# Causal attention with a search for row maxima: the interleaving clock counts steps by their columns

## The edit

Each call of `next` on a generator does one step and returns how far the clock of its stream moves. Before, a unit (j, n) moved its stream by n + 1 in equal steps, in search and attention alike, ten for each j. Afterwards the steps of a unit move it in proportion to their columns: a search chunk by its columns over 512, a score step and a value step alike by the columns of their key tile over 512, and two closing steps by 0.3 each in the search and 1.0 each in attention. Both lists are scaled so that a j still takes ten. The two inserted steps of a search unit, for projection and maxima, come after its first and second chunk, while their weights of 0.3 stand at the end of the list. The starting counts of the streams stay.

```diff
+            def weighted(chunks, weights, unit):
+                weights = iter(weights)
+                for _ in chunks:
+                    yield next(weights) * unit
+
+            def search_weights(n):
+                for pr in range(2):
+                    for qt in range(4 * n, 4 * n + 4):
+                        for c in range(n + 1):
+                            yield min(512, (qt + 1) * 128 - c * 512) / 512
+                for _ in range(2):
+                    yield 0.3
+
+            def attention_weights(n):
+                for kt in range(4 * n + 4):
+                    w = 512 - max(0, (kt - 4 * n) * 128)
+                    for pr in range(2):
+                        yield w / 512
+                        if pr == 1 and kt:
+                            yield w / 512
+                yield 1.0
+                yield 1.0
+
+            SEARCHED, ATTENDED = (10 / sum(sum(f(n)) for n in range(NQ)) for f in (search_weights, attention_weights))
+
             def everything(qk, phase, prep, v, main, last):
                 def seek():
                     for u in range(NJ * NQ):
-                        yield from at_pace(prep(*divmod(u, 4)), (u % 4 + 1) / (8 * (u % 4) + 10))
+                        yield from weighted(prep(*divmod(u, 4)), search_weights(u % 4), SEARCHED)
                     yield from at_pace(last(), 0.1)
 
                 def attend():
                     for u in range(NJ * NQ):
-                        yield from at_pace(main(*divmod(u, 4)), (u % 4 + 1) / (12 * (u % 4) + 13))
+                        yield from weighted(main(*divmod(u, 4)), attention_weights(u % 4), ATTENDED)
```

## The computation

```python
# num_heads = 16, so head_size = 16; B = 2, S = 2048
scores = einsum('bhtc,bhkc->bhtk', q, k) * head_size ** -0.5
scores = where(causal, scores, -inf)
attn   = softmax(scores)
out    = einsum('bhtk,bhkc->bhtc', attn, v)       # then the output projection
# feed-forward of this layer: sqrt((xn @ cos(a))**2 + (xn @ sin(b))**2)
x = x + attention(xn) + feed_forward(xn)
```

## Baseline

| what | value |
|---|---|
| time, median of 3 runs | 3786.46 us (3785.43 to 3786.76) |
| profiled execution: its own time | 3784.59 us |
| its span in the profile | 3782.7 us |
| PE busy | 3477.6 us (92%) |
| DVE busy | 2468.2 us (65%) |
| ACT busy | 1726.8 us (46%) |
| POOL busy | 1165.8 us (31%) |
| granted TensorE clock, mean | 0.952 |
| PE, 3700 to 3783 us | 65.98 us busy of 83 |

### Profiler output for the unedited kernel

How to read it: one execution, slowest core, us unless ns; L and a number is a source line. 1 busy time by engine, 2 the same in 40 slices (tenths; PEclk the granted TensorE clock), 3 DMA queues, 4 the chain that set the end, 5 groups by cost and what they waited for, 6 DMA issues and landing times.

```text
span 3782.7 us, 47778 instructions
## 1 busy us (share of the span) xinstructions
PE 3477.6 (92%) x16468; PEld 2074.2 (55%) x16468; DVE 2468.2 (65%) x6381; ACT 1726.8 (46%) x3237; POOL 1165.8 (31%) x1190
## 2 busy tenths in 40 slices
PE   8799999987999989999869999999899999999998
PEld 7577777744655555555536677777543333433332
DVE  3544444365799999999965434443568888678884
ACT  2144433332334433344334544443346666666666
POOL 0322222142355565555632322222211111111111
PEclk7799999988999999999989999999899999999999
DMA  3144545421576676767750000000101111111100
GB/s 112 62 169 167 182 171 184 150 64 51 165 215 204 207 231 201 213 201 208 230 159 3 1 1 1 1 1 1 48 22 30 23 22 34 32 34 27 34 18 23
DMA packets 107155, 368.87 MB, mean 98 GB/s; under 512 B 27249, under 2 KB 41089, under 8 KB 96929
## 3 DMA queue, kind: packets, MB, share of 16 engines
q0 software_dynamic: 57664, 302.82, 25.5%
q1 hardware_dynamic: 48160, 60.90, 5.7%
q10 hardware_dynamic: 1088, 2.10, 0.2%
HBM read 322.59 MB, written 17.69 MB: 90 GB/s over the span
## 4 chain that ended last, share of the span: by engine, by line
PE 66%; DVE 23%; ACT 6%; issue 3%; POOL 1%; DMA 1%; POOLq 0%; DVEq 0%; SPq 0%; ACTq 0%
PE ps L184 52%; PE ps L2637 5%; DVE pm L2785 5%; DVE mi L1642 2%; PE ps L1507 2%; DVE hacc L1682 2%; DVE gathB L1719 2%; DVE ps L2788 2%; ACT P L2918 2%; PE ps L2126 1%; DVE mx L1638 1%; PE ps L556 1%; DVE tm L1596 1%; PE ps L546 1%; PE ps L581 1%
## 5 line engine op out<-in xcount | busy, mean ns | idle before, releaser
L2918 ACT ACTIVATE P<-ps 128x512 f32<-128x512 f32 (+3 forms) x1280 | 586.5, 548 | 200.8 <-PE ps L184 199.4
L2785 DVE TENSOR_REDUCE pm<-ps 128x1 f32<-128x512 f32 x768 | 484.1, 682 | 105.5 <-PE ps L184 105.4
L1860 POOL DMA_INDIRECT gathB<-in_tab,idx x256 | 286.5, 1119 | 315.1 <-PE ps L1507 244.9
L184 PE MATMUL ps<-QS,KS 64*128 64x512 f32 (+3 forms) x1280 | 330.8, 417 | 17.1 <-DVE pm L2785 13.3
L1860 POOL DMA_INDIRECT gathA<-in_tab,idx x256 | 268.1, 1047 | 195.2 <-DVE mx L1638 117.5
L184 PE MATMUL ps<-KS,QS 63*128 63x512 f32 (+3 forms) x1280 | 304.2, 421 | 16.6 <-DVE pm L2788 6.2
L2975 POOL TENSOR_SCALAR_AFFINE_SELECT P<-P 128x256 f32<-128x256 f32 x256 | 103.2, 407 | 695.4 <-ACT P L2918 694.5
L2637 PE MATMUL ps<-P,Va 128*32 128x512 f32 (+3 forms) x2560 | 302.3, 544 | 5.7 <-POOL P L2975 2.9
L184 PEld LDWEIGHTS ps<-QS,KS 64*128 64x128 f32 x1280 | 156.5, 187 | 219.4 <-DVE pm L2785 79.4
L184 PEld LDWEIGHTS ps<-KS,QS 63*128 63x128 f32 x1280 | 142.9, 187 | 208.7 <-DVE pm L2785 66.2
L2788 DVE CUSTOM_DVE_ANT_0 ps<-ps,past 128x128 f32<-128x128 f32 (+3 forms) x512 | 239.6, 513 | 23.9 <-PE ps L184 21.9
(11 more groups left out here) (390 smaller groups left out, 6954.5 us busy)
## 6 DMA issues: line engine op xcount, KB each, us to landing
ys_sorted<-moe SPq DMA_DIRECT2D x71, 128.0 KB
KS<-hi SPq DMA_DIRECT2D x256, 32.0 KB, 1.9
QS<-hi SPq DMA_DIRECT2D x256, 32.0 KB, 1.9
gathA<-in_tab,idx POOLq DMA_INDIRECT x256, 5.9
gathB<-in_tab,idx POOLq DMA_INDIRECT x256, 5.2
KS<-lo SPq DMA_DIRECT2D x128, 32.0 KB, 1.9
QS<-lo SPq DMA_DIRECT2D x128, 32.0 KB, 2.0
out<-xT SPq DMA_DIRECT2D x8, 512.0 KB, 3.2
```

What stands on the lines that cost most here:

```text
L184: m = pe.matmul(out, w, x, start=start and i == 0, stop=stop and i == len(pairs) - 1, skip_group_check=True)
L1860: pool.indirect_dma_start(out=(GA, GB)[half][:, h, :], out_offset=None, in_=d[f"tab{half}"], in_offset=bass.IndirectOffsetOnAxis(ap=idx[t ...
L2785: v = dve.tensor_reduce(m, p, AX.X, ALU.max)
L2918: act.activation(P_[:, hh, off:BW], psx.tile("s2", j, n, kt, pr, hh)[:, off:BW], ACT.Exp).then_inc(*psx.emptied(MN.act, "s2", j, n, kt, pr ...
```

## Measured

Run time stayed within half a per cent, up by 0.41%.

The changed kernel took 3801.7 us (median of 17 runs, 3796.44 to 3814.05); the kernel before, timed beside it, 3786.46 us. The ratio is 1.0041, with a 95% interval of 1.0028 to 1.0054: slower by 0.4%, or 15 us. The profiled execution took 3815.21 us for a span of 3813.2 us, more than any of the 17 runs, so its span overstates the median loss.

What follows compares the result with a forecast made beforehand. PE was taken as nearly always busy in the last layer, 190.50 of 200 us. Savings of 10 to 40 us less 13 us charged gave about 11 us net, so 3775 us, between 3748 and 3806.

Steps and rivals of the forecast that it cites:

- the spacing of steps inside a unit: Beside a unit's last four key tiles, about 5.5 search pairs in place of 8.5, DVE 6.9 us in place of 10.7.
- their lead of five parts: Weights of search and attention in the last layer keep their lead of five units, so no transfer comes later than needed.
- The gain forecast for attention: At attention's narrow key tiles, fewer search pairs alongside, so DVE no longer binds: 0.3 to 1.3 us saved per unit.
- 10 to 40 us saved: Gross saving at the last four key tiles: 0.3 to 1.3 us in each of 32 units.
- 13 us charged: Cost of 0.4 us per unit: fewer search steps between attention's parts, and search weights two chunks late.
- waited less for DVE's full maxima: Weight loads waited 67.9 us for DVE's maxima before; fewer search pairs beside narrow key tiles were to ease DVE.
- priced a search pair on PE like a score pair: By busy time over count, a full search or score pair was put at about 0.57 us of PE.
- The rival by the mask: PE waits for the masked exponential at two narrow key tiles per unit, 0.5 us each, near 3812 us; slower had 0.28.
- The late weights: Search weights taken two chunks late sometimes put full search pairs back to back; part of the 0.4 us per unit.

## Looking back

### Why the prediction was wrong

**The main cause.** The kernel got slower, 3801.7 us against 3786.46, ratio 1.0041 (1.0028 to 1.0054), because the new clock also changes how far each unit of the search moves its stream: 0.8, 1.9, 3.1 and 4.2 parts of ten in place of 1, 2, 3 and 4. With those lengths alone put back, and every other weight of the change kept, the kernel took 3784.5 us, ratio 0.9997 (0.9983 to 1.0011). The same shows in the trace, at full clock on both sides: from one group of four heads to the next, 123.60 us in the changed kernel and 119.93 us with the old lengths.

**What failed in the forecast.** It put the time at 3775 us, 11 us saved, with 3748 to 3806 as its range. The measured time lies inside the range and on the other side of the time before. The forecast costed only the spacing of steps inside a unit. Of the lengths of the units it said only that search and attention keep their lead of five parts, so that no transfer comes too late. That was an argument about dependencies; the mix of work was left out, that is, which steps of attention stand beside each search unit. The failed step is that omission, a term put at nothing. It was worth the whole sign: putting the old lengths back took 0.44% off the ratio, about 17 us, and a period became 3.7 us shorter.

**How the lengths act is only partly known.** With the old lengths PE was idle for 5.21 us of a period in place of 7.76, and busy for 114.72 us in place of 115.84. It waited less for DVE's full maxima (0.9 us in place of 2.2) and for the masked ones (0.6 in place of 1.0). One wait of 0.77 us was gone: a projection, made early in the second search unit, fills one of the ring of seven PSUM banks, and in the changed kernel the transposition of maxima is the seventh tile after it and needs that bank back from ACT and DVE. With the old lengths it is the fifth and takes another bank, and a value step of 1.07 us stands between the two as well. This wait does not decide the time by itself, since with attention alone going by its columns PE also waited 0.9 us for the same release in a period, and that kernel was the fastest. Nor is it a matter of the smallest search unit alone. Of the 3.7 us, 1.2 lie in the part up to the copy of its maxima (13.91 and 12.72 us) and 1.85 in the part before the copy for n = 2 (37.69 and 35.84 us). That the smallest unit needs its tenth is an argument and was not tested. By the page before, a full maximum keeps DVE busy for 0.63 us (484.1 us for 768) and a masked one for 0.47 us on average (239.6 for 512). With about 1.3 us for the projection's remainder and the last steps of the maxima, that gives the smallest unit about 9% of DVE's search work, where the old clock gives it 10% and the new one 8%.

**The lengths alone, and the clock.** With the new search lengths as the only change the kernel took 3790.33 us, ratio 1.0022 (1.0011 to 1.0034), and at full clock a period took 121.8 us, against 120.5 to 121.3 before. So the lengths cost 0.4 to 1.2 us a period alone and 3.7 us together with the weights by columns: the loss is mostly one of the combination. With the new lengths in both streams and equal steps inside the units the kernel took 3798.53 us, ratio 1.0055 (1.0043 to 1.0067), but that is no second proof. Its trace falls to half clock in every period, and its runs had a mean granted clock of 0.949, against 0.954 for the changed kernel and for the kernel before. An estimate by span times clock gives it no loss at all apart from the clock (3605 and 3606 us). The kernel with the search by columns alone, 3806.0 us, ratio 1.0067 (1.0053 to 1.0081), is like it, at 0.9475. Which steps make the clock fall in these orders was not followed.

**What was right.** The gain forecast for attention is real. With only attention's steps going by their columns and the search as before the kernel took 3770.69 us, ratio 0.9977 (0.9968 to 0.9986), or 9 us saved, beside the 11 us forecast. That the sizes agree is partly luck, because the 11 us were a net of 10 to 40 us saved and 13 us charged, the charge partly for late search weights, which this kernel does not have. In the changed kernel the weight loads of the scores also waited less for DVE's full maxima, 55.6 us in place of 67.9 between 2900 and 3700 us, but all waits of the weight loads of scores and search together came to 345.3 us in place of 342.0. The forecast priced a search pair on PE like a score pair, 0.57 us; the view it was read from gives 0.51 us for a search pair (187.8 us for 732 matmuls).

**The rival by the mask.** The strongest way to a slower kernel was said to be PE waiting for the masked exponential at the narrow key tiles, ending near 3812 us. (Its own terms, two waits of 0.5 us in each of 32 units, give 32 us and so 3818.) The wait did grow: weight loads of value steps waited for the mask for 32.2 us over the layer, 14.2 before. It is not what separates the slow kernel from the one with the old search lengths: from 2850 to 3690 us they waited 23.8 us in the first and 24.5 us in the second, which is 17 us faster. With attention alone by columns they waited 24.3 us over the layer, and the kernel was the fastest.

**The late weights.** The forecast charged 13 us for weights that come two chunks late and for the closer chain of attention. With each search chunk given its own weight the kernel took 3796.59 us, ratio 1.0046 (1.0031 to 1.006), which the runs cannot tell from the changed one. Its periods at full clock are shorter, 122.4 to 122.7 us in place of 123.6 to 124.05. So the late weights may cost some 10 us over eight groups, an estimate from the traces alone, and the runs neither show nor exclude it.

**What stays open.** With old search lengths the weights inside a search unit still leave 0.9997 in place of the 0.9977 without them, though the periods are alike, 119.93 and 119.68 us. In the traces the difference lies at the start of the layer: the output of the fourth attention unit is copied at 2931.8 us in the first and at 2926.9 us in the second. Of these 4.9 us, 2.0 are there before the first maxima are copied, and about 1.7 go to a stretch of 3.4 us at half clock, at 2910 us in the first. One trace of each does not say whether this is so in every run.

**How it could have been seen.** The page's busy shares hide the loss: PE is busy for 92% of the span before and after, and for 115.42 and 115.84 us of the two periods. The Trainium skill, page "Perfetto Trace Analysis", section "Identifying the Most-Contended Engine", warns that the busy share of matmuls is no good measure of how close a kernel is to its roofline. No run here puts the share beside a roofline; it was too coarse for this loss, 91.9% before and 91.6% after. The same page, section "Optimization Strategy", advises to look for the gaps on the engine that one optimizes and for what releases it. Here idle PE in a period is 5.90, 7.76 and 5.21 us in the kernel before, the changed one, and the changed one with the old search lengths, which rank as their periods of 121.32, 123.60 and 119.93 us do. The trace agrees so far and no further: with attention alone by columns PE is idle for 6.12 us, and its period, 119.68 us, is the shortest.

### What to carry to other kernels

When two streams are interleaved by a clock, a weighting has two effects: how the steps inside a unit are spaced, and how far the unit as a whole moves. Forecast both, and change them apart, and each stream alone. Here one half was worth -0.23% and the other +0.67% on its own. In a kernel that repeats, the length of a period in the trace separates variants that differ by a few tenths of a per cent, but compare only periods at the same granted clock. Here one short stretch at half clock made a period of 121.8 us look like one of 123.3. The start of the stage has to be looked at beside it. A variant with the same total loss need not lose it in the same way.

### What the runs showed of the hardware

The durations of single instructions did not move with their order: full maxima 682 and 683 ns, full exponentials 609 and 605 ns, eight value matmuls 1.06 and 1.07 us. The granted clock did. With the same instructions in another order, the traces with equal steps and new lengths and with the search by columns alone spent 71 and 75 us of the last layer at the lower of the two levels, and those of the kernel before and the changed one 26 and 36 us. A stretch of 3.4 us at that level took 1.5 us (11.36 and 12.86 us for the same part), and one of 6.8 us took 2.4 us. Times of one kernel spread by up to 0.7% between runs (the kernel before from 3773.95 to 3800.45 us in 17 runs), more than the effect, so a single pair of runs could have shown the wrong sign.
